# Two layers of cross attention on one core: the weighting behind the fourth scores pass of a unit moves behind the fifth where no projection stands between them

### Which function is being tuned?

```python
# layer 0 (x: 8x56x512, ctx: 8x1500x512)
Q = (x @ Wq.T + bq);  K = (ctx @ Wk.T + bk);  V = (ctx @ Wv.T + bv)      # split in 32 heads of 16
attn = softmax(where(mask, einsum('blhd,bvhd->bhlv', Q, K) / sqrt(16), -inf))
x = layernorm(x + einsum('bhlv,bvhd->blhd', attn, V) @ Wo.T + bo) * ln_g + ln_b
# layer 1
Q = (layernorm(x) * gamma + beta) @ Wq1.T;  K = V = ctx                  # split in 32 heads of 16
probs = softmax(where(mask1, einsum('bhsd,bhtd->bhst', Q, K) * 16 ** -0.5, -inf))
out = x + einsum('bhst,bhtd->bhsd', probs, V) @ Wout.T
```

### What does the change do?

In `plain`, the group behind the fourth pass (`g == 3`) gets no `weigh` token any more when its stint `two` is empty. What remains there is the round of maxima, and in one unit each a vector step on the side. The `weigh` token behind the fifth pass (`g == 4`) then finds two groups not yet weighted, the third and the fourth, and does both in one go. Waits, buffers and arithmetic stay as they are, and the order of additions into `pv_ps` too. By the plan, 27 of the 64 units have an empty `two`: three in `first_units`, three of each of the six turns and one more in the first of them, and five in `last_units`.

```diff
@@ -88,7 +88,7 @@
     groups = [list(OPEN)]
     for g in range(1, G):
         stint = {1: one, 3: two, 5: three}.get(g, ())
-        groups.append((list(stint) or ["weigh"]) + ["R"] * (g < G - 1) + list(at.get(f"g{g}", ())))
+        groups.append((list(stint) or ["weigh"] * (g != 3)) + ["R"] * (g < G - 1) + list(at.get(f"g{g}", ())))
     return groups
```

### What does the profiler show before the change?

The page is one execution under the profiler, slowest core; times in us unless marked ns, Lnnn a source line. Parts: engine busy times, 40 slices in busy tenths (PEclk is TensorE's granted clock), DMA queues, the critical chain, the costliest instruction groups (busy, mean ns, idle before and its releaser), DMA issues.

```text
span 1484.6 us, 42586 instructions
## 1 busy us (share of the span) xinstructions
PE 1418.8 (96%) x18048; PEld 1132.1 (76%) x18048; DVE 880.3 (59%) x2292; ACT 588.2 (40%) x1194; POOL 678.1 (46%) x662
## 2 busy tenths in 40 slices
PE   5998999999999999999999999999999999999897
PEld 3777777877887778877888778887788777887775
DVE  5156536686366654667546773567636676457673
ACT  2234423453344433445234443344434443344343
POOL 0325224662356533564345633466334563256575
PEclk9999999999999999999999999999999999999999
DMA  9654432344514553236623466133441445221420
GB/s 348 212 191 174 173 126 84 122 157 149 182 64 150 172 196 126 84 131 216 215 79 115 136 202 237 57 123 128 168 151 64 147 140 197 77 64 58 138 67 28
DMA packets 117289, 209.66 MB, mean 141 GB/s; under 512 B 9724, under 2 KB 90492, under 8 KB 116508
## 3 DMA queue, kind: packets, MB, share of 16 engines
q1 hardware_dynamic: 116988, 206.60, 40.5%
q10 hardware_dynamic: 112, 0.34, 0.1%
HBM read 153.96 MB, written 76.57 MB: 155 GB/s over the span
## 4 chain that ended last, share of the span: by engine, by line
PE 81%; DVE 10%; DMA 4%; issue 3%; ACT 1%; POOL 0%; POOLq 0%; SPq 0%; ACTq 0%; DVEq 0%
PE sc_ps L747 19%; PE job_ps L670 18%; PE job_ps L683 17%; PE pv_ps L768 10%; PE max_ps L707 9%; DVE max_ps L989 5%; PE job_ps L783 4%; PE job_ps L795 2%; PE job_ps L813 2%; DVE recip L1010 2%; DMA max_keys<-mask_rows 1%; DVE xt_lo L976 1%; DMA wk_lo<-weights 1%; DVE chunk_max L989 1%; DMA weights<-in_Wk0T_dram 1%
## 5 line engine op out<-in xcount | busy, mean ns | idle before, releaser
L989 DVE CUSTOM_DVE_ANT_0 max_ps<-max_ps,bias_row 112x500 f32<-112x500 f32 x768 | 507.3, 701 | 302.1 <-PE max_ps L707 301.4
L1212 POOL TENSOR_TENSOR acc<-acc,probs 125x448 f32<-125x448 f32 x384 | 444.9, 1181 | 225.8 <-ACT probs L948 225.8
L948 ACT ACTIVATE probs<-sc_ps 125x448 f32<-125x448 f32 x768 | 380.6, 542 | 412.4 <-PE sc_ps L747 276.8
L1212 POOL TENSOR_TENSOR acc<-probs 125x448 f32<-125x448 f32 x128 | 144.7, 1151 | 374.0 <-ACT probs L948 374.0
L747 PE MATMUL sc_ps<-max_rows,max_keys 64*125 64x224 f32 x1536 | 226.8, 270 | 12.1 <-DVE max_rows L1001 9.4
L768 PE MATMUL pv_ps<-probs,vals 125*32 125x112 f32 x6144 | 206.0, 265 | 0.6 <-ACT probs L948 0.5
L747 PEld LDWEIGHTS sc_ps<-max_rows,max_keys 64*125 64x125 f32 x1536 | 171.3, 186 | 17.8 <-DVE max_rows L1001 10.2
L683 PE MATMUL job_ps<-wv_hi,xt_hi 128*125 128x512 f32 x384 | 159.0, 414 | 9.8 <-ACT vals L900 7.6
L768 PEld LDWEIGHTS pv_ps<-probs,vals 125*32 125x32 f32 x6144 | 139.4, 110 | 32.3 <-issue 1.0
L670 PE MATMUL job_ps<-xt_hi,wk_hi 128*128 128x500 f32 x384 | 156.8, 408 | 3.1 <-DVE xt_lo L976 3.1
L683 PE MATMUL job_ps<-wv_lo,xt_hi 128*125 128x512 f32 x384 | 152.1, 396 | 0.0
(11 more groups left out here) (92 smaller groups left out, 2271.4 us busy)
## 6 DMA issues: line engine op xcount, KB each, us to landing
vals<-in_ctx_dram SPq DMA_DIRECT2D x32, 750.0 KB
context_turned<-in_ctxT_dram SPq DMA_DIRECT2D x7, 3000.0 KB, 18.5
mem_hi<-context_hi SPq DMA_DIRECT2D x28, 750.0 KB, 6.8
xt_lo<-context_turned SPq DMA_DIRECT2D x21, 1000.0 KB, 5.2
context_hi<-xt_hi SPq DMA_DIRECT2D x21, 1000.0 KB, 4.6
context_lo<-xt_lo SPq DMA_DIRECT2D x21, 1000.0 KB, 7.5
mem_lo<-context_lo SPq DMA_DIRECT2D x27, 750.0 KB, 4.4
wo<-in_Wo0T_dram SPq DMA_DIRECT2D x8, 1024.0 KB, 9.7
```

The lines of the kernel that those rows point to most:

```text
L948: nc.scalar.activation(tile_of(n).rearrange("p j c -> p (j c)"), sc_ps[n % SC][0:TP, 0:W], ACT.Exp).then_inc(s_exp, 1)
L989: nc.vector.tensor_tensor_reduce(out=bank, in0=bank, in1=bias_row[:, layer, c * CW:(c + 1) * CW], scale=1.0, scalar=FLOOR, op0=ALU.add, op ...
L1212: nc.gpsimd.tensor_tensor(acc[0:TP, h, :], first, probs[0:TP, n % RING * W:(n % RING + 1) * W], ALU.add).then_inc(s_acc, 1)
```

### What were the times without the change?

| what | value |
|---|---|
| median of the runs | 1485.8 us |
| the profiled execution, its own time | 1486.52 us |
| its span, first to last instruction | 1484.6 us |
| granted TensorE clock, mean | 0.990 |
| busy: PE / DVE / POOL / ACT | 96% / 59% / 46% / 40% |
| chain that ended last: PE / DVE / DMA | 81% / 10% / 4% |
| one exponential (`probs`, L948), mean of 768 | 542 ns |
| PE idle before scores (L747), waiting for exponentials (L948), in all | 0.9 us, 3 times |

### Faster or slower?

Slower: a run takes 0.66% more time than it did.

The changed kernel takes 1496.41 us (median of 5 runs, 1494.34 to 1499.79) against 1485.8 us before (median of 5, 1482.41 to 1489.54): ratio 1.0066, 95% interval 1.0046 to 1.0087, so about 9.8 us slower. The profiled execution took 1494.67 us, its span is 1492.9 us, its granted clock 0.988. Busy times hardly move (PE from 1418.8 to 1425.3 us; DVE 879.2, ACT 588.3 and POOL 679.0 after, each within 1.1 us of before): the same work is there.

A forecast was written before the change was run, and what follows sets the result against it. The prediction took TensorE to set the pace where the change acts: +0.38 us for two weightings less 0.1 us from the next round, put at +0.2 to +0.3 us in 27 units, about +6 us: 1491.5 us, 8 in 10 between 1484 and 1496.5.

The forecast's parts named there:

- joining saves at best 0.33 us of TensorE time a unit: One scores/weighting switch fewer in 27 units: 0.14 us from two weightings in a row, 0.19 from a cheaper round of maxima.
- the fifth pass would begin when the first half's exponential ends, and end about where it did: Fifth scores pass, held by the fourth group's exponential, begins about 613.99 instead of 614.13 us and ends near 615.15 as now.
- the joined weighting costs 0.38 us and the next round gives 0.1 back: Behind the fifth pass, two weightings take 0.90 us instead of 0.52; the next round, no longer waiting for VectorE, returns 0.1.
- the exponential of the fifth group would still end ahead of weighting and round: Started after the first joined weighting, as the ring's second half frees later, this exponential still ends before weighting and round do.
- a unit loses 0.2 to 0.3 us, about 6 us in all: Sum of the steps: +0.2 to +0.3 us per changed unit, times 27, unhidden because these units are mostly bound by PE.
- The way to the other side: The exponential's wait is covered, TensorE runs on through the round, saving 0.33 us 27 times, 9 us: 1477 us; faster 0.11.

### Why the prediction had the direction right and the size too small

The prediction was 1491.5 us, 5.7 us slower, with a range of 1484 to 1496.5; the kernel took 1496.41 us, 9.8 us slower by the ratio of 1.0066. Slower was held the likeliest case, with a chance of 0.55. The range held the time by 0.1 us only, and that is luck.

The words used below: a unit takes its positions in six groups. For each group TensorE makes a scores pass, ScalarE two exponentials (one per half) and TensorE a weighting; a round of maxima is two TensorE matmuls that stand between passes, with two reductions on VectorE behind them. Times of a unit are medians of 15 repeated units from the middle of the kernel.

**Main cause.** Joining saves TensorE work and costs it cover. In the old order a weighting (0.52 us) stood between the fourth and the fifth scores pass and another between the fifth and the sixth; each, with the round of maxima behind it, gave ScalarE and VectorE the time they need before the next pass. In the new order the fifth pass waits, and the sixth too. The repeated unit went from 17.50 to 17.91 us. With the two exponentials and the two reductions that these passes wait for cut short, it took 17.37 us in the new order, and still 17.50 in the old one. So these cuts took 0.54 us of waits off a unit, joining with the waits so shortened gives 0.13 us, and the two make the 0.41 us lost.

**That joining saves at best 0.33 us of TensorE time a unit** (0.14 for two weightings in a row, 0.19 for a round that stays between scores passes): right in kind, but the second term rests on a thin row. The round of 0.22 us, which the prediction placed between two passes, stood between the two parts of one split pass, and in the new order no round could show this saving, since a wait stood behind it. With the three waits cut short, the chain of the new order differs from the old one so: fourth pass 1.10 for 1.05 us (+0.05); from there to the end of the fifth pass 0.21 + 0.04 + 1.13 = 1.38 for 0.52 + 0.41 + 0.87 = 1.80 (-0.42); weighting of two groups for one (+0.38); the round behind it 0.41 for 0.51 (-0.10); sixth pass 0.87 for 0.92 (-0.05). The sum is -0.14, the 0.13 us of the unit. A round of 0.22 and a pass of 0.87 would have made 1.09 instead of 1.38; that 0.29 stayed lost, as even a 0.21 us exponential begins only when the pass before is done. The Trainium skill ("TensorEngine Tiling (Array Packing)", Key Properties) says that changing the tiling mode drains TensorE. The traces agree in that weighting (tiles of 32 columns) and scores (64 rows) cost more where they alternate: a round of maxima took 0.41 us behind a weighting and 0.22 inside a scores pass. That the drain is the reason for these prices no run shows.

**That the fifth pass would begin when the first half's exponential ends, and end about where it did**: right in time. From the start of the weighting behind the third pass to the end of the fifth pass it was 4.16 us before and 4.14 after. But the reason was half of it. The prediction named the exponential alone; the round of maxima ahead of the pass waited as long, for VectorE to give back the banks of the round before. It had been 1.98 us from round to round (611.84 to 613.82), was 1.37 in the new order (615.37 to 616.74), and VectorE needs about 1.4 us for the two reductions of a round, which begin 0.5 us after the round does. Cutting the exponential alone left 17.88 us, cutting the reductions alone 17.88, cutting both 17.55. A third of a microsecond hung on two waits at once and was given back by neither alone.

**That the joined weighting costs 0.38 us and the next round gives 0.1 back**: both measured so (0.52 to 0.90, 0.51 to 0.41).

**That the exponential of the fifth group would still end ahead of weighting and round**: this step failed, and it is most of the missing size. That exponential needs its tile of the four-tile ring, which the first of the joined weightings frees; it began 0.71 us after the weightings did, where one weighting alone takes 0.52, and ended 0.05 us ahead of the sixth pass, which it had held. The pass took 1.05 us instead of 0.92, +0.13. Cutting this exponential as well took the unit from 17.55 to 17.37 us. The trace before showed the same pattern one step earlier, behind the double weighting of the third pass:

```profile
610.93 0.97 PE L768 MATMUL pv_ps<-probs,vals 125*32 125x112 f32 x32
611.64 0.98 ACT L948 ACTIVATE probs<-sc_ps 125x448 f32<-125x448 f32 x2 [1.20 <-PE pv_ps L768]
```

Here too the exponential began 0.71 us after the weightings, and the pass behind the round took 1.05 us. The prediction took its example of a held pass from this very place and did not carry it over to the sixth pass, which the change puts in the same position.

**That a unit loses 0.2 to 0.3 us, about 6 us in all**: the term was mis-sized. The sum of the steps is -0.02 + 0.38 - 0.10 + 0.13 = +0.39 us where the prediction, without the last, had 0.28 at most and took 0.21 for its total without a reason. The 15 repeated units lost 0.41 us each; units whose stint behind the second pass is empty as well lost 0.23 to 0.30. The 27 changed units together lost 9.9 us in the profile. Two of them stand apart: the first took 1.8 us more, but moves by up to 3 us from one execution to the next, and the third took 1.1 us less in every run of the new order, as VectorE and not TensorE ends it. The other 25 lost 9.3 us.

**The way to the other side**, that the wait is covered and 9 us are saved, did not occur: nothing but the round was left to cover the wait, and the fifth pass waited. Even a kernel in the new order that leaves out most of the work of the three waits was only 0.2% faster than before (ratio 0.9978, 0.9962 to 0.9994).

What stays open: why single units move by 1 to 4 us from one execution to the next. With only the fourth group's exponential cut short the kernel took 1499.64 us, though its repeated units were 0.03 us shorter than the changed kernel's; by the intervals of the two ratios (1.0052 to 1.0105 and 1.0046 to 1.0087) these two kernels can't be told apart.

### What carries over to other kernels?

Work that TensorE does between two steps that depend on another engine is cover, and moving it away is paid for with the wait it hid, even when the move saves a switch: here 0.13 us saved against 0.54 us of uncovered waits in a unit. Before joining two pieces, list all that the next step waits for, the banks of side work (the maxima) and the ring slots that the moved piece frees, and put a time to each. When cutting one suspected wait changes nothing, cut its neighbour too: two waits that end together hide each other (17.88 us with either cut, 17.55 with both).

### What did the runs show of the hardware that was not expected?

A scores pass that an exponential releases takes longer than one that runs on: 1.05 to 1.13 us in the chain against 0.87. Part of it is that 0.21 us pass from its first matmul pair to the second instead of 0.10; the rest was not traced. The exponential need not be the reason for this gap, as it also stands behind the turn matmul (602.52 to 602.73 us in the kernel before). With the exponential that held the sixth pass cut short, the pass went from 1.06 to 0.87 us. The two kinds of step that were cut did not shrink in proportion to their columns: the exponential over 448 columns took 0.54 us and over 56 columns 0.21; the reduction over 500 columns 0.69 and over 100 columns 0.27.
